# Sixteen-head attention stacks without zero-fill: 48- and 51-row products, and rows of ones brought by a DMA

**Trace summary.** One profiled execution on the slowest core, in us unless ns is written; L12 is line 12 of the kernel. 1 busy time (PEld: TensorE's weight loads), 2 busy tenths in 40 slices (PEclk: granted clock), 3 DMA queues, 4 the chain that ended last, 5 costly groups with the idle time before them and its releaser, 6 DMA issues.

```text
span 701.3 us, 7547 instructions
## 1 busy us (share of the span) xinstructions
PE 490.7 (70%) x2801; PEld 284.5 (41%) x2802; DVE 411.3 (59%) x640; ACT 279.1 (40%) x611; POOL 197.3 (28%) x96
## 2 busy tenths in 40 slices
PE   4984875871037225699402789989996899899967
PEld 4572322320013113355201754358852343488522
DVE  4327993436976327942599956656642566556423
ACT  0313993424020400178211017537725176387341
POOL 4520600009930000000297405414410064143200
PEclk9995999896568757799955799999998999999989
DMA  8007000000000575000000000000000000000000
GB/s 347 32 2 273 26 1 0 0 1 0 0 0 0 102 112 56 6 7 1 1 0 0 1 0 1 1 1 1 3 0 0 1 0 1 0 2 1 1 0 30
DMA packets 9338, 17.75 MB, mean 25 GB/s; under 512 B 2790, under 2 KB 7718, under 8 KB 8918
## 3 DMA queue, kind: packets, MB, share of 16 engines
q1 hardware_dynamic: 9302, 17.28, 9.4%
HBM read 14.92 MB, written 2.36 MB: 25 GB/s over the span
## 4 chain that ended last, share of the span: by engine, by line
PE 50%; DVE 25%; ACT 13%; DMA 6%; issue 4%; SPq 1%; POOL 0%; DVEq 0%; ACTq 0%
PE ps L1508 6%; ACT arena L372 5%; PE ps L1574 4%; PE ps L1538 3%; PE ps L1453 3%; PE ps L1462 3%; DMA qk_scratch<-arena 3%; PE ps L1522 3%; DVE sm L1204 3%; DMA arena<-qk_scratch 2%; DVE arena L1320 2%; PE ps L1444 2%; PE ps L651 2%; PE ps L1481 2%; PE ps L1558 2%
## 5 line engine op out<-in xcount | busy, mean ns | idle before, releaser
L1661 POOL TENSOR_TENSOR arena<-arena 128x1024 f32<-128x1024 f32 x16 | 37.7, 2359 | 88.0 <-DVE arena L1700 88.0
L1508 PE MATMUL ps<-arena 128*128 128x128 f32 (+1 forms) x256 | 53.5, 328 | 5.2 <-DVE arena L1712 3.9
L1099 ACT ACTIVATE arena<-ps 128x1024 f32<-128x1024 f32 x32 | 31.0, 1021 | 65.0 <-PE ps L1013 64.9
L1307 POOL TENSOR_TENSOR arena<-arena 128x1024 f32<-128x1024 f32 x5 | 15.1, 3031 | 147.4 <-ACT arena L1281 146.9
L1270 PE MATMUL ps<-pack_sb,arena 128*128 128x128 f32 x160 | 23.7, 321 | 40.3 <-DVE arena L1320 30.9
L1204 DVE TENSOR_REDUCE sm<-ps 128x8 f32<-128x2048 f32 (+1 forms) x19 | 35.8, 1945 | 24.8 <-PE ps L1053 24.8
L1053 PE MATMUL ps<-arena 128*128 128x256 bf16 x128 | 24.2, 354 | 37.3 <-DMA arena<-qk_scratch 28.8
L1732 DVE TENSOR_REDUCE sm<-ps 128x4 f32<-128x512 f32 (+1 forms) x32 | 26.4, 825 | 37.9 <-PE ps L1510 36.1
L1508 PEld LDWEIGHTS ps<-arena 128*128 128x128 f32 x256 | 38.5, 190 | 15.4 <-DVE arena L1712 6.1
L372 ACT ACTIVATE arena<-ps,sm 128x256 f32<-128x256 f32 x112 | 41.0, 919 | 9.4 <-PE ps L305 9.4
L1270 PEld LDWEIGHTS ps<-pack_sb,arena 128*128 128x128 f32 x160 | 23.1, 235 | 40.9 <-DVE arena L1320 31.2
(11 more groups left out here) (325 smaller groups left out, 1170.4 us busy)
## 6 DMA issues: line engine op xcount, KB each, us to landing
pack_sb<-pack SPq DMA_DIRECT2D x2, 2118.5 KB, 10.4
pack_sb<-pack SPq DMA_DIRECT2D x1, 1876.0 KB, 10.8
qk_scratch<-arena SPq DMA_DIRECT2D x4, 384.0 KB, 8.0
arena<-qk_scratch SPq DMA_DIRECT2D x4, 384.0 KB
arena<-qk_scratch SPq DMA_DIRECT2D x4, 256.0 KB
pack_sb<-pack SPq DMA_DIRECT2D x1, 1001.5 KB, 6.7
arena<-pack SPq DMA_DIRECT2D x1, 979.0 KB, 4.8
pack_sb<-pack SPq DMA_DIRECT2D x1, 836.5 KB, 12.1
```

Source lines behind the costliest of these rows:

```text
L1099: act.activation(probs[u % 4], banks(2 * (u % 2)), ACT.Exp, scale=HD ** -0.5).then_inc(sem("probs_ready"), 1)
L1508: mm(ps[:, o:o + n], q_l[h][:, tile[t]], k_l[h // 2][:, k0:k0 + n], start=True, stop=False, skip_group_check=True)
L1661: pool.tensor_tensor(k_l[j % 4], k_l[j % 4], l_rot[j % 2], ALU.add).then_inc(sem("l_roped"), 1)
```

**Timings so far.**

| What | Value |
|---|---|
| measured, median of 3 | 702.45 us |
| profiled execution, span | 701.3 us |
| PE / DVE / ACT / POOL busy | 490.7 / 411.3 / 279.1 / 197.3 us |
| POOL memset L958, start and duration | 157.63, 13.75 us |
| DVE L721, start and duration | 164.21, 7.72 us |
| DVE L834, start and duration | 175.59, 10.58 us |
| granted clock 171.4 to 205.0 us | 0.50 |
| granted clock 265 to 275, 275 to 285, 285 to 295 us | 0.77, 0.67, 0.53 |
| granted clock 295 to 340 us | 1.00 |
| PE busy 305 to 320, 320 to 340 us | 14.72, 16.32 us |
| first pass of products (L1053): wait for the stacks' DMA | 28.8 us in 2 waits |

**Task.**

```python
x = x + L0_attn(...)                        # 16 heads, first attention
c = L0_cond2(x, ...)                        # norms, gathers, small MLP
x = x + L0_ffn(c)                           # quantised feed-forward layer
x = x + L1_attn(L1_cond(x), ...)            # differential attention  <- the stacks
x = x + L1_ffn(L1_cond2(x), ...)            # two local-attention layers

def L0_ffn(x):                              # quantize_a16: amax over the whole tensor
    hidden = gelu(quantize_a16(x) @ W_in_sim + b_in)
    return quantize_a16(hidden) @ W_out_sim + b_out

def L1_attn(x):                             # 16 heads of 8 features, 256 tokens
    q, k, v = ...                           # heads 0..7 and heads 8..15
    a = softmax(q @ k.T * 8 ** -0.5)        # per batch and head
    x1, x2 = a[:8] @ v[:8], a[8:] @ v[8:]
    return concat([x1 - lv * x2, x2]) @ Wp.T + bp
```

**Patch.** The zero-fill of both stacks and the fill of 32 rows of `k_st` with ones are gone from GpSimd; it fills a tensor of 3 by 1024 ones earlier instead, and a DMA copies that 16 times side by side into rows 48 to 50 of `k_st`. The maxima go to rows 48 to 50 of `q_st`. The products of the first pass read 48 partitions, those of the second pass 51. The waits on the fills are dropped, and the later counts of the same semaphore are 3 lower.

```diff
-        MAX_ROW = 64
+        STACK = 6 * HD
+        WITH_MAX = STACK + 3
+        ones_rows = sb("ones_rows", [3, TOK], BF16)
...
         def pool_clear(pool):
+            pool.memset(ones_rows[:, :], 1.0).then_inc(sem("ones_ready"), 1)
             for n in range(2):
                 pool.memset(l_probs[n][:, :], 0.0).then_inc(sem("cleared"), 1)
 
-        def pool_clear_stacks(pool):
+        def pool_clear_values(pool):
             pool.wait_ge(*prepared("x1_ready"))
             pool.memset(v9, 1.0).then_inc(sem("cleared"), 1)
-            pool.wait_ge(sem("ln_centred"), 6)
-            pool.memset(q_st, 0.0).then_inc(sem("cleared"), 1)
-            pool.memset(k_st, 0.0).then_inc(sem("cleared"), 1)
-            pool.wait_ge(sem("cleared"), 5)
-            pool.memset(k_st[MAX_ROW:MAX_ROW + 32], 1.0).then_inc(sem("cleared"), 1)
...
-        def stacked(st, h, first, count):
-            return st[:, h * TOK + first:h * TOK + first + count]
+        def stacked(st, h, first, count, rows):
+            return st[0:rows, h * TOK + first:h * TOK + first + count]
...
+                if u == 0:
+                    pe.wait_ge(sem("ones_stacked"), 16)
...
-                        last = mm(bank[:, kt * S:(kt + 1) * S], stacked(k_st, h, b * S + kt * P, P),
-                                  stacked(q_st, h, b * S, S), start=True, stop=True)
+                        last = mm(bank[:, kt * S:(kt + 1) * S], stacked(k_st, h, b * S + kt * P, P, WITH_MAX),
+                                  stacked(q_st, h, b * S, S, WITH_MAX), start=True, stop=True)
...
-                        last = mm(ps[:, c:c + S], stacked(q_st, h + r, b * S + qt * P, P),
-                                  stacked(k_st, h + r, b * S, S), start=True, stop=True)
+                        last = mm(ps[:, c:c + S], stacked(q_st, h + r, b * S + qt * P, P, STACK),
+                                  stacked(k_st, h + r, b * S, S, STACK), start=True, stop=True)
...
         def sync_stack(sp):
 
+            sp.wait_ge(sem("ones_ready"), 1)
+            sp.wait_ge(sem("ln_centred"), 6)
+            sp.dma_start(k_st[STACK:WITH_MAX].rearrange("p (h t) -> p h t", h=H),
+                         rep(ones_rows[:, :].unsqueeze(1), [3, H, TOK])).then_inc(sem("ones_stacked"), 16)
...
-                if half == 0:
-                    sp.wait_ge(sem("cleared"), 6)
...
-                sp.dma_start(q_st[MAX_ROW:MAX_ROW + 3].rearrange("p (h t) -> p h t", h=H)[:, :, halves[n]],
+                sp.dma_start(q_st[STACK:WITH_MAX].rearrange("p (h t) -> p h t", h=H)[:, :, halves[n]],
...
-            dve.wait_ge(sem("cleared"), 6)
+            dve.wait_ge(sem("cleared"), 3)
```

More of the change, by code:

```diff
@@ L1496, in pe_local @@
             pe.wait_ge(sem("q_placed"), 8 * (l + 1))
-            pe.wait_ge(sem("cleared"), 15)
+            pe.wait_ge(sem("cleared"), 12)
             def scores(u):
@@ L1602, in act_local @@
                     if j == 1:
-                        act.wait_ge(sem("cleared"), 15)
+                        act.wait_ge(sem("cleared"), 12)
                     for x in range(2):
@@ L1842, in _ @@
             pool_rope(pool)
-            pool_clear_stacks(pool)
+            pool_clear_values(pool)
             pool_token(pool)
```

**Effect.** The kernel now needs 3.8% less time.

The changed kernel took 677.03 us (median of 4 runs) against 701.65 us before (median of 4), 24.6 us less. One of the four, at 685.36 us, was in a slower state of the chip; the ratio from the fast runs alone is 0.9623 with a 95% interval of 0.9571 to 0.9674: 3.8% faster. The profiled execution spans 675.4 us.

What follows compares the result with a forecast made beforehand. The prediction took VectorE, held up by the GpSimd fills, to set the end there: 7.0 us at L721 plus 23.3 us from L833 to L835 gave 30.3 us saved, the rest small; forecast 672 us, 8 times in 10 between 665 and 679.

Steps and rivals of the forecast that it cites:

- The forecast of 30.3 us for the fills' stretch: Ahead of the feed-forward layer: without fills L721 gives 7.0 us, L833 to L835 give 23.3 us, all on the chain.
- That the fills held VectorE, though no semaphore tied the two: At L721, L834 and L835: each ends only when a GpSimd fill ends; the same operation takes 0.75 us with GpSimd idle.
- the dropped waits and the ones DMA: Before the stacks' data: waits give nothing, fills having ended long before; the DMA moves 98 KB at about 158 us, queues idle.
- Fewer rows do not shorten a product: TensorE's products: same columns, so no shorter; the first pass waits for VectorE's reductions anyway.
- some microseconds either way: TensorE's clock may shift by a stage, having been 0.50 during waits for VectorE and 0.53 to 0.77 in the first pass.
- the case in which the kernel would end slower: Fills not holding VectorE, and fewer rows keeping clock 0.50 from 295 to 340 us: up to 30 us, about 730; chance 0.01 (over 1%).

**Why the prediction was right, and 5 us too low.**

**The main cause.** The change made the kernel faster because it took three GpSimd fills of about 14 us each away from beside VectorE's work. Each fill kept a VectorE `tensor_scalar` operation (one tensor in, the other operands constants or columns) waiting until the fill ended, and these operations were the critical path of the quantisation ahead of the feed-forward layer. The stretch that holds them took 43.56 us before and 13.31 us after, 30.25 us less. With the fills alone put back into the changed kernel the stretch took 43.56 us again, and the kernel 706.8 us.

**The forecast of 30.3 us for the fills' stretch was right.** It was read from durations: operations of 7.73, 10.7 and 14.22 us that ended 0.6 us after the end of a fill, which is about what such an operation takes by itself, against 0.75 us for the same form and shape at another place. They came out at 0.82, 0.9 and 0.70 us, and the stretch at 30.25 us.

**That the fills held VectorE, though no semaphore tied the two, was right, and the form matters.** In the kernel before, operations with two tensor inputs (L518, 0.69 us) and reductions (L831, 1.22 us) ran beside the fills at their usual speed. With the four operations beside the fills rewritten to two tensor inputs and all fills kept, the three large ones took 1.28, 1.28 and 1.23 us, the one on 128x4 elements 0.16 us, and the kernel 688.7 us instead of 702.5. It was not the full gain, because the third fill then held the next one-input operation for 14.20 us: a fill stays a trap for whatever `tensor_scalar` comes up beside it. The Trainium skill, page "SBUF — State Buffer", section "Who interferes with whom", gives a mechanism: GpSimd shares a pair of SBUF ports with VectorE, a VectorE instruction in a two-port mode (which `tensor_scalar` can enter) and a GpSimd instruction lock each other out for the whole instruction, and two SBUF inputs contend only with a GpSimd instruction that reads. The traces agree where they can test it: the same operation (L721) beside the same fill took 7.72 us as a `tensor_scalar` and 1.28 us with two tensor inputs. They agree on the other direction too: a fill that came due while a `tensor_scalar` was at work was recorded with 14.30 or 14.18 us, and the second fill, where it met only two-input operations, with 13.75 us in place of 14.30. So VectorE delayed the fills by about 0.5 us each, and they VectorE by much more. That a port is what is locked, the runs here cannot show.

**That the dropped waits and the ones DMA are worth nothing was right.** From L837 to the first product of the first pass it took 55.66 us before and 55.45 after.

**"Fewer rows do not shorten a product" was right; that they would cost nothing was wrong.** At full clock a product of 256 columns took 273 ns over 128 partitions and 269 ns over 51, at 0.50 at most 421 ns over 128 and 418 ns over 48. But that the clock would come out even is the step that failed. The prediction allowed "some microseconds either way" for TensorE's clock and put its centre at zero. It named fewer rows and the clock only in the case in which the kernel would end slower, and priced that at up to 30 us. The mechanism was real and its cost 5 us. Products over 48 or 51 partitions left the granted clock at 0.50 (1.2 GHz) for the whole first pass and the start of the second, where 128 partitions, most of them zeros, had brought it to 1.00 (2.4 GHz) for parts of the first pass and from its end on. Four kernels form a square, by the time from the first product to the addition behind both passes:

| | 128 partitions | 48 or 51 partitions |
|---|---|---|
| GpSimd fills | 81.12 us (before) | 85.87 us |
| no GpSimd fills | 81.53 us | 86.07 us (after) |

The fills move this stretch by 0.2 to 0.4 us, the partitions by 4.5 to 4.75. In the kernel with the fills, 128 partitions and rewritten VectorE operations this stretch began 13 us earlier than before and took 81.14 us. Each value is read from one execution, but the three with 128 partitions agree within 0.4 us and the two with fewer within 0.2. So it is not the moment at which the stage begins that kept the clock down. Nor is it that the ones and the maxima lie in other rows and the ones come by DMA, as both kernels without GpSimd fills have this in common. The whole kernels say the same: with the partitions alone changed the kernel took 706.8 us against 702.5 before, and with 128 partitions and no GpSimd fill, the fastest of the five kernels, 673.2 us against 677.0 after.

**Why it cost 5 us and not 30.** In the first pass VectorE's reductions (2.2 us per step) set the pace, and a step's products took 1.9 us even at 0.50. From the first product of the first pass to the first one of the second it took 37.18 us before and 37.53 after, and from there to the addition behind both passes 43.94 and 48.54 us: nearly all of the loss lies in the second pass. There TensorE set the chain: eight value products took 1.82 us in place of 0.98, until the clock rose at about 278.7 us. The second pass runs its 51-partition products among fp32 value products over 128 partitions; TensorE was busy without a gap from 271.1 us on, and there the clock did rise. The prediction's price assumed that it would not.

**The sum.** 30.25 us from the fills and 0.2 between them and the first pass, less 4.95 for the clock, is 25.5. The spans differ by 25.9 and the medians by 24.6: the stretches on either side of the change, untouched by it, moved by +1.2 and -1.6 us. Such shifts belong to single executions; the start of the second L511 lay between 153.1 and 158.1 us in the five profiled kernels, with nearly the same instructions before it. That is as much as the clock cost, and the reason to compare this cost by the stretch and not by the span.

The Trainium skill, page "TensorE: Matmul & The Clock Gate", section "What's actually happening", says that the clock follows how busy TensorE has been recently. Here TensorE had been busy for 2.18 of 2.50 us at 0.50 before the clock rose with 128 partitions, and for 2.19 us in one such stretch after the other without a rise with 48. The busy time in the profile's rows does not tell the two apart, so for this kernel the measurement decides: the partitions that a product reads counted as well, and partitions that hold only zeros counted too.

Not settled is which of the two passes' partitions matters more, as both were changed together in every run, and whether fewer than 128 (64, for example) would do. Why the partitions matter to the clock is open as well.

**What to carry to other kernels.**

When a short VectorE operation shows 7 to 14 us and ends where a GpSimd operation ends, treat it as a wait: price it at the duration of its twin elsewhere, and look at every `tensor_scalar` on the chain near the fill, since moving or rewriting one can let the fill hold the next. Rewriting has a price of its own where no fill runs: L721 took 0.81 us as a `tensor_scalar` without fills and 1.28 us with two tensor inputs beside one. Fills of scratch memory on GpSimd belong beside stretches in which VectorE reduces, reads two tensors or is idle, or go to a DMA (5 MB of zeros by DMA cost nothing that could be seen here). And cutting the partitions of a product saved no time by itself here and kept TensorE's clock low; where a stage's clock is up only for part of the time, zero rows may be worth keeping, and one run tells.

**What the runs showed of the hardware that was not expected.**

- Products of 256 columns over 48 or 51 partitions left the granted clock at 0.50 for 50 us, at the same number of products per 20 us (64) with which products over 128 partitions, mostly zeros, had a mean clock of 0.76.
- A fill of 32 partitions took about as long as one of 128 with the same elements on each (14.18 against 13.75 and 14.30 us) and held VectorE to its end as well.
- A `tensor_scalar` on 128x4 elements was held too (L833, 10.19 us before, 0.23 after), while those on 128x1 elements right before it ran in 0.15 to 0.16 us beside the same fill.
